# A gated linear recurrence and a quantised MLP on eight cores: five stored weight blocks in place of seven, and GpSimd's add behind VectorE's in down

## The edit

Of each unit of A, BC, FGU and FD only blocks 0, 1, 3, 4 and 6 are kept in DRAM. `PLACE` puts the seven blocks in the ring in the order 2, 0, 1, 3, 4, 6, 5, so that the five lie side by side. A later use loads the five (three and two), and VectorE forms blocks 2 and 5 in the ring with two subtractions (`resum`), called beside `assemble`, one unit ahead; TensorE waits for them at positions 2 and 5. Units of O keep seven blocks. In down VectorE adds the bank as soon as bank and residual tile are there, GpSimd adds ScalarE's copy behind it, in the order 11, 22, 12, and the stores wait for GpSimd; SyncE's order of loads and stores in down is changed with it.

```diff
+PLACE = (1, 2, 0, 3, 4, 6, 5)
...
-    cw = {"A": dram("cw_a", [8, P, 7, 1024], BF16, "Internal"),
-          "BC": dram("cw_bc", [16, P, 7, 1024], BF16, "Internal"),
+    cw = {"A": dram("cw_a", [8, P, 5, 1024], BF16, "Internal"),
+          "BC": dram("cw_bc", [16, P, 5, 1024], BF16, "Internal"),
...
+            elif pos in (2, 5):
+                t.wait_ge(v_re, 2 * d["n_re"] + (1 if pos == 2 else 2))
...
+        def resum(u):
+
+            if u >= len(units) or units[u]["asm"] or units[u]["st"] == "O":
+                return
+            d, n = units[u], 2 * units[u]["n_re"]
+            v.wait_ge(m_w[u % 2][0], 16 * (d["n_ld"] + 1))
+            consumed(v, u - 2, 0)
+            consumed(v, u - 2, 1)
+            tt(blk(u, 2), blk(u, 3), blk(u, 0), ALU.subtract).then_inc(v_re, 1)
+            v.wait_ge(v_re, n + 1)
+            tt(blk(u, 5), blk(u, 1), blk(u, 2), ALU.subtract).then_inc(v_re, 1)
...
                 assemble(u0 + q + 1)
+                resum(u0 + q + 1)
...
                 v.wait_ge(p_pos[1], mq + 1)
-                v.wait_ge(g_fk, 3 * n + 1)
+                v.wait_ge(m_fx[b][0], 16 * (n // 2 + 1))
                 out(t11, "b", v_y11)
                 v.wait_ge(p_pos[4], mq + 1)
-                v.wait_ge(g_fk, 3 * n + 3)
+                v.wait_ge(m_fx[b][2], 16 * (n // 2 + 1))
                 out(t22, "a", v_k3)
                 v.wait_ge(p_pos[5], mq + 1)
+                v.wait_ge(m_fx[b][1], 16 * (n // 2 + 1))
                 out(t12, "c", v_y12)
...
-                        s.wait_ge(g_fk, 3 * n + j - 1)
+                        s.wait_ge(g_fk, 3 * n + (0, -1, 1)[j])
...
                 g_.wait_ge(a_k[0], mq + 1)
-                g_.wait_ge(m_fx[b][0], 16 * (n // 2 + 1))
+                g_.wait_ge(v_y11, n + 1)
                 tt(S[:, t11], S[:, T_FK[3 * n % 2]], S[:, t11], ALU.add).then_inc(g_fk, 1)
+                g_.wait_ge(a_k5, mq + 1)
+                g_.wait_ge(v_k3, mq + 1)
+                tt(S[:, t22], S[:, T_FK[(3 * n + 2) % 2]], S[:, t22], ALU.add).then_inc(g_fk, 1)
...
-            c0, c1 = (0, 4) if sub == 0 else (4, 7)
+            c0, c1 = (0, 3) if sub == 0 else (3, 5)
...
-                q_.dma_start(dst[:, 2:7], src[:, 2:7, 0:sz]).then_inc(m_save[u % 2], 16)
+                q_.dma_start(dst[:, 2:5], src[:, 3:6, 0:sz]).then_inc(m_save[u % 2], 16)
...
-            q_.wait_ge((v_y11, v_y12, v_k3, v_y21)[j], m0 + step + 1 if j == 2 else n + 1)
+            q_.wait_ge((g_fk, g_fk, g_fk, v_y21)[j], (3 * n + 1, 3 * n + 3, 3 * n + 2, n + 1)[j])
...
-                for j in range(3):
-                    load_fx(ph, step + 1, j)
+                load_fx(ph, step + 1, 0)
                 store_y(ph, step, 0)
-                load_fx(ph, step + 1, 3)
                 if step % 2 == 1:
                     load(u + 2, 0)
+                load_fx(ph, step + 1, 2)
+                load_fx(ph, step + 1, 1)
+                load_fx(ph, step + 1, 3)
                 store_y(ph, step, 2)
                 store_y(ph, step, 1)
```

More of the change, by code:

```diff
@@ L54, in build_nc @@
           "FD": dram("dw_fd", [8, P, 4, 768], I32)}
-    cw = {"A": dram("cw_a", [8, P, 7, 1024], BF16, "Internal"),
-          "BC": dram("cw_bc", [16, P, 7, 1024], BF16, "Internal"),
+    cw = {"A": dram("cw_a", [8, P, 5, 1024], BF16, "Internal"),
+          "BC": dram("cw_bc", [16, P, 5, 1024], BF16, "Internal"),
           "O": dram("cw_o", [8, P, 7, 1024], BF16, "Internal"),
-          "FGU": dram("cw_fgu", [12, P, 7, 1024], BF16, "Internal"),
-          "FD": dram("cw_fd", [8, P, 7, 768], BF16, "Internal")}
+          "FGU": dram("cw_fgu", [12, P, 5, 1024], BF16, "Internal"),
+          "FD": dram("cw_fd", [8, P, 5, 768], BF16, "Internal")}
     c_xn = dram("c_xn", [P, 4, 4, L], BF16, "Internal")
@@ L153, in build_nc @@
     v_asm = sem("v_asm")
+    v_re = sem("v_re")
     v_st1 = sem("v_st1")
@@ L198, in build_nc @@
     n_ld = [0, 0]
-    n_asm = 0
+    n_asm = n_re = 0
     first_step = []
@@ L216, in build_nc @@
             units.append(dict(st=st, idx=idx, last=last, ends=ends, head=head, asm=asm,
-                              n_asm=n_asm, n_ld=n_ld[len(units) % 2], saves=0, sums=0))
+                              n_asm=n_asm, n_re=n_re,
+                              n_ld=n_ld[len(units) % 2], saves=0, sums=0))
             if asm:
                 n_asm += 1
-            else:
+            elif st != "O":
+                n_re += 1
+            if not asm:
                 n_ld[(len(units) - 1) % 2] += 1
@@ L256, in blk @@
     def blk(u, i, m=None, nk=8):
+        if units[u]["st"] == "O":
+            return RG[:, u % 2, i]
         if units[u]["st"] == "FD":
-            return RG[:, u % 2, i, 0:768]
+            return RG[:, u % 2, PLACE[i], 0:768]
         if m is None:
-            return RG[:, u % 2, i]
-        return RG[:, u % 2, i, 512 * m:512 * (m + 1)]
+            return RG[:, u % 2, PLACE[i]]
+        return RG[:, u % 2, PLACE[i], 512 * m:512 * (m + 1)]
     def consumed(e, u, sub):
@@ L891, in stage_bc @@
                 assemble(u0 + i + 1)
+                resum(u0 + i + 1)
                 if m == 1:
@@ L1008, in stage_fd @@
                     assemble(u0 + step // 2 + 1)
+                    resum(u0 + step // 2 + 1)
                 v.wait_ge(p_pos[6], mq + 1)
@@ L1097, in dve_program @@
                 assemble(u0 + 8)
+                resum(u0 + 8)
             elif st == "FGU":
@@ L1427, in raw @@
                         g_.wait_ge(v_asm, 5 * o["n_asm"] + 5)
-                g_.dma_start(RG[:, u % 2, 0:2, 0:sz], src[:, 0:2]).then_inc(m_raw[u % 2], 16)
+                    elif o["st"] != "O":
+                        g_.wait_ge(v_re, 2 * o["n_re"] + 2)
+                g_.dma_start(RG[:, u % 2, 1:3, 0:sz], src[:, 0:2]).then_inc(m_raw[u % 2], 16)
                 g_.dma_start(STG[:, u % 2, 0:sz], src[:, 2]).then_inc(m_raw[u % 2], 16)
@@ L1561, in stage_fd @@
                 g_.wait_ge(a_k[0], mq + 1)
-                g_.wait_ge(m_fx[b][0], 16 * (n // 2 + 1))
+                g_.wait_ge(v_y11, n + 1)
                 tt(S[:, t11], S[:, T_FK[3 * n % 2]], S[:, t11], ALU.add).then_inc(g_fk, 1)
+                g_.wait_ge(a_k5, mq + 1)
+                g_.wait_ge(v_k3, mq + 1)
+                tt(S[:, t22], S[:, T_FK[(3 * n + 2) % 2]], S[:, t22], ALU.add).then_inc(g_fk, 1)
                 g_.wait_ge(a_k[1], mq + 1)
-                g_.wait_ge(m_fx[b][1], 16 * (n // 2 + 1))
+                g_.wait_ge(v_y12, n + 1)
                 tt(S[:, t12], S[:, T_FK[(3 * n + 1) % 2]], S[:, t12], ALU.add).then_inc(g_fk, 1)
-                g_.wait_ge(a_k5, mq + 1)
-                g_.wait_ge(m_fx[b][2], 16 * (n // 2 + 1))
-                tt(S[:, t22], S[:, T_FK[(3 * n + 2) % 2]], S[:, t22], ALU.add).then_inc(g_fk, 1)
                 if step % 2 == 1:
@@ L1608, in load @@
             consumed(q_, u - 2, sub)
+            if o["st"] != "O" and not o["asm"]:
+                q_.wait_ge(v_re, 2 * o["n_re"] + 2)
             if o["asm"]:
@@ L1613, in load @@
                 stored(d)
-            c0, c1 = (0, 4) if sub == 0 else (4, 7)
+            if d["st"] == "O":
+                c0, c1 = (0, 4) if sub == 0 else (4, 7)
+                q_.dma_start(RG[:, u % 2, c0:c1], cw["O"][d["idx"]][:, c0:c1]
+                             ).then_inc(m_w[u % 2][sub], 16)
+                return
+            c0, c1 = (0, 3) if sub == 0 else (3, 5)
             sz = 768 if d["st"] == "FD" else 1024
-            q_.dma_start(RG[:, u % 2, c0:c1, 0:sz], cw[d["st"]][d["idx"]][:, c0:c1]
+            q_.dma_start(RG[:, u % 2, c0 + 1:c1 + 1, 0:sz], cw[d["st"]][d["idx"]][:, c0:c1]
                          ).then_inc(m_w[u % 2][sub], 16)
@@ L1638, in save @@
                 q_.wait_ge(m_raw[u % 2], 32 * d["saves"])
-                q_.dma_start(dst[:, 0:2], src[:, 0:2, 0:sz]).then_inc(m_sraw[u % 2], 16)
+                q_.dma_start(dst[:, 0:2], src[:, 1:3, 0:sz]).then_inc(m_sraw[u % 2], 16)
             else:
                 q_.wait_ge(v_asm, 5 * d["n_asm"] + 5)
-                q_.dma_start(dst[:, 2:7], src[:, 2:7, 0:sz]).then_inc(m_save[u % 2], 16)
+                q_.dma_start(dst[:, 2:5], src[:, 3:6, 0:sz]).then_inc(m_save[u % 2], 16)
         def load_x(n, second, f):
```

## What the kernel has to compute

```python
def layer(x):                                   # 8 x 4096 x 1024, float32
    h = layernorm(x)
    xn = rms_norm(h) * norm_w
    u = (xn @ in_w + in_b) * sigmoid(xn @ gate_w + gate_b)      # stage A, INNER = 2048
    b, c, d = u @ b_w.T + b_b, u @ c_w.T + c_b, u @ d_w.T + d_b # stage BC (d is folded into O)
    hs = scan(lambda h, b_t: a * h + b_t, b)                    # over the 4096 tokens
    x1 = x + h + ((c * hs + d) @ out_w.T + out_b)               # stage O
    z = layernorm(x1)
    f = silu(z @ wg.T) * (z @ wu.T)                             # stage FGU, HIDDEN = 3072, int32 weights / 127
    return x1 + f @ wd.T                                        # stage FD, "down"
```

## The kernel as it stood

| | |
|---|---|
| median of 3 runs | 3004.19 us (2952.53 to 3111.41) |
| the profiled execution's own time | 2944.97 us |
| its span on the slowest core | 2943.4 us (2913.3 to 2943.4 over the cores) |
| TensorE matmuls busy | 2657.3 us, 90% |
| VectorE, ScalarE, GpSimd busy | 56%, 31%, 31% |
| mean granted TensorE clock | 0.960 |
| moved by DMA | 569.03 MB, mean 193 GB/s |

### Its profile

How to read it: one execution, slowest core, us unless ns; L and a number is a source line. 1 busy time by engine, 2 the same in 40 slices (tenths; PEclk the granted TensorE clock), 3 DMA queues, 4 the chain that set the end, 5 groups by cost and what they waited for, 6 DMA issues and landing times.

```text
span 2943.4 us, 41683 instructions; the slowest of 8 cores (2913.3 to 2943.4 us)
## 1 busy us (share of the span) xinstructions
PE 2657.3 (90%) x11984; PEld 1173.0 (40%) x11984; DVE 1656.2 (56%) x2398; ACT 907.3 (31%) x1487; POOL 912.9 (31%) x783
## 2 busy tenths in 40 slices
PE   5859978899999985997897899999999999899998
PEld 2324433344444432433333344444444444343443
DVE  0467776745567448653883356674556745742542
ACT  2225312115311123531441243311531114331441
POOL 3004343512211115243654232351221123433333
PEclk9979989999999997998998899999999999999999
DMA  9969999884455757679658845677445576458227
GB/s 160 208 206 230 234 225 225 233 250 153 157 176 173 224 153 189 207 198 249 178 154 221 248 155 189 214 213 231 147 158 177 176 232 198 154 168 261 76 92 238
DMA packets 208556, 569.03 MB, mean 193 GB/s; under 512 B 19920, under 2 KB 64976, under 8 KB 187344
## 3 DMA queue, kind: packets, MB, share of 16 engines
q1 hardware_dynamic: 177504, 509.74, 54.8%
q0 software_dynamic: 30832, 56.63, 13.1%
HBM read 461.96 MB, written 160.96 MB: 212 GB/s over the span
## 4 chain that ended last, share of the span: by engine, by line
PE 63%; DMA 14%; DVE 10%; issue 6%; SPq 2%; POOL 2%; ACT 2%; DVEq 0%; POOLq 0%; ACTq 0%
PE pb L302 62%; DMA c_x<-s 3%; DMA c_w<-e 3%; DMA y<-s 2%; DVE ring L668 2%; DVE e L668 2%; DMA s<-c_x 2%; DMA f_d<-dw_d 2%; DVE s L668 1%; POOL s L1412 1%; SPq L1785 1%; DVE hfa L668 1%; DMA s<-x 1%; PE pb L340 1%; DVE xn2b L668 1%
## 5 line engine op out<-in xcount | busy, mean ns | idle before, releaser
L302 PE MATMUL pb<-u,ring 128*128 128x512 bf16 x4480 | 1007.5, 383 | 47.2 <-DVE ring L668 29.2
L302 PEld LDWEIGHTS pb<-u,ring 128*128 128x128 bf16 x4480 | 440.1, 99 | 592.0 <-issue 80.5
L668 DVE TENSOR_TENSOR s<-pb,s 128x512 f32<-128x512 f32 x608 | 413.8, 689 | 449.0 <-PE pb L302 391.0
L302 PE MATMUL pb<-xn,ring 128*128 128x512 bf16 x1792 | 402.9, 388 | 31.9 <-DVE xn L668 29.3
L302 PE MATMUL pb<-xn2a,ring 128*128 128x512 bf16 x1344 | 315.4, 395 | 66.8 <-DVE ring L668 31.8
L1111 ACT ACTIVATE s<-pb 128x512 f32<-128x512 f32 x320 | 188.8, 596 | 538.0 <-PE pb L302 512.6
L1412 POOL TENSOR_TENSOR s<-s 128x512 f32<-128x512 f32 x144 | 182.1, 1270 | 486.7 <-ACT s L1113 242.6
L302 PE MATMUL pb<-xn2b,ring 128*128 128x512 bf16 x1344 | 297.0, 380 | 15.8 <-DVE s L668 7.5
L1412 POOL TENSOR_TENSOR ch<-s 128x512 bf16<-128x512 f32 x96 | 131.8, 1374 | 486.6 <-DVE s L668 401.1
L302 PEld LDWEIGHTS pb<-xn,ring 128*128 128x128 bf16 x1792 | 177.9, 100 | 255.3 <-issue 67.8
L1113 ACT ACTIVATE s<-pb,s_bias 128x512 f32<-128x512 f32 x192 | 131.9, 687 | 439.9 <-PE pb L302 430.7
(11 more groups left out here) (129 smaller groups left out, 2256.5 us busy)
## 6 DMA issues: line engine op xcount, KB each, us to landing
ring<-cw_bc SPq DMA_DIRECT2D x48, 1024.0 KB, 5.8
ring<-cw_bc SPq DMA_DIRECT2D x48, 768.0 KB, 5.3
s<-c_x SPq DMA_DIRECT2D x142, 256.0 KB, 5.9
ring<-cw_o SPq DMA_DIRECT2D x32, 1024.0 KB, 6.4
c_x<-s SPq DMA_DIRECT2D x128, 256.0 KB, 7.2
ring<-cw_o SPq DMA_DIRECT2D x32, 768.0 KB, 6.9
ring<-cw_a SPq DMA_DIRECT2D x24, 1024.0 KB, 5.5
ring<-cw_fgu SPq DMA_DIRECT2D x24, 1024.0 KB, 5.4
```

The lines of the kernel that those rows point to most:

```text
L302: return t.matmul(out, lhsT, rhs, start=start, stop=stop, skip_group_check=True)
L668: return v.tensor_tensor(out, a, b, op)
```

## Forecast, written ahead of the run

TensorE, busy 90% of the span, was taken to bound the kernel. 24 + 12 + 5 - 12 = 29 us off about 2950 us gives 2921; with a few for spread, 2925 us was predicted, 8 times in 10 between 2880 and 2985.

## Measured

New time over old: 0.9891, so faster.

The changed kernel takes 2918.12 us (median of 4 runs, 2917.27 to 2921.89). The kernel before, run beside it, took 2952.24 us at best. The ratio is 0.9891, 95% interval 0.9862 to 0.9920: about 32 us less. (The ratios here leave out runs in which one die was held at a lower clock; with them the median of before is 2978.36 us.)

The account below looks back on a forecast made before the run.

Parts of the forecast that it names:

- the gain of smaller stores: Units that pair 0 forms: storing 1.25 in place of 1.75 MB takes 12 us off b and c, 5 off like units.
- the gain of the new order of adds: Down: VectorE's add no longer comes behind GpSimd's three adds, which takes 24 us off.
- 12 us for BC of pair 0: The 16 units of b and c, 310 to 565 us: 8.4 MB less, 37 us of transfer, gives 12 us off.
- 5 for the rest: The other units like those of b and c where pair 0 forms weights: 5 us off.
- only the part behind a late load shrinks: b and c of pair 0: TensorE waits mostly for VectorE's forming, of which only the part behind late loads shrinks.
- the 37.8 us of waiting for VectorE's add: Down: TensorE's 29 waits for line 996 over 32 steps, 1.3 us each, of which 24 us was to be won.
- The subtractions, 12 us forecast: Later uses: two subtractions in each of 104 loaded units, 144 us of VectorE, delay evictions behind the scans and add 12 us.
- forecast at 182 us: From 1740 to 1980 us: VectorE's busy time rises from 160 to about 182 of 240 us with 16 more units' work.
- the 0.69 us taken for them: Later uses: each of a loaded unit's two subtractions takes about 0.69 us of VectorE, 1.4 us a unit.
- The way to the other side: Subtractions ahead of evictions and scans: half reach TensorE (72 us), only down's 24 us is won, and the time is 2998 us.

## Looking back

### Why the prediction was right, and which of its steps were not

The sum was right: 29 us off were forecast (2925 us stated), 32 us came (2918 us, ratio 0.9891). That was partly luck: the gain of smaller stores was put 17 us too low (34 came) and the gain of the new order of adds 15 us too high (9 came), and the two errors cancelled. In this part the length of a stage is the mean over the eight cores, in one execution of each kernel; down 1 to 4 are the four runs of the down product, and forming is stages A and BC and the first gate-and-up pass of pair 0.

**The main cause** is the smaller store of the weights while pair 0 forms them. TensorE stands still there because of full DMA engines (95% busy from 310 to 565 us before): a raw load cannot start until its ring slot has been stored, VectorE cannot form the blocks until the load lands. With seven blocks stored again and everything else of the change kept, the kernel took 1.0050 of the time before (1.0010 to 1.0091), against 0.9891 for the change; with the five blocks stored in just as many transfers it kept 0.9902. With five blocks kept and down put back as it was, the mean span over the cores was 2909.2 us, so 20 of the 25 us between 2929.4 and 2904.3 came without the new order of adds. The stages that form weights went from 495 to 473 us on average over the cores, and the two runs of down that still share the DMA engines with stores from 204 to 192 us. Where the DMA engines had room, nothing was won: the second gate-and-up pass, which also stores two blocks less per unit, had them 65% busy before and took 176 us in both kernels.

**Smaller stores in the units that pair 0 forms, 17 us forecast: too low.** The prediction took 12 us for BC of pair 0 and 5 for the rest. BC alone gave 13.3 us (261.2 to 247.9), right in size; A gave 4.8 and the first gate-and-up pass 4.0. The term that was missing is down 1 and 2, 12 us, which was booked under the new order of the adds. The reasoning, that only the part behind a late load shrinks, held: TensorE's wait for formed blocks in BC fell from 29.2 to 23.2 us and did not vanish. That is half of the 12 us by which BC became shorter on the two cores read (264 to 252 us). Another 4 us is TensorE's own time: it was busy 222.5 us before and 218.5 after for as many matmuls, at a mean granted clock of 0.92 and 0.95. The prediction had no term for that.

**Down, 24 us forecast for VectorE's add ahead of GpSimd's: right for all of down, wrong in its cause.** Down shortened by 24.2 us in sum. But with five blocks kept and down put back as it was, it already shortened by 15.2 us; the new order of the adds brings 9 more, and made alone in the kernel before it gave 7.7. The step that failed is the one that read the 37.8 us of waiting for VectorE's add as time to be won in every run of down. In down 3 and 4 it was: there GpSimd's adds were the last to come, and the two went from 162 to 155 us by the new order alone. But only 12.5 of the 37.8 us lie there (in the kernel before, 2628 to 2943 us):

```profile
PE pb L302 <- DVE s L996: 12.5, 16, 2.3
```

The other 25.3 us lie in down 1 and 2, and there nothing was won. With the new order made alone in the kernel before, both stages together took 204.0 us against 204.2. TensorE now waits about as long for ScalarE's eviction of position 3 (line 1117 in the kernel before, 1118 in that run, 1147 in the changed kernel). In down 1, first the kernel before, then that run:

```profile
PE pb L302 <- DVE s L996: 15.0, 8, 6.7
PE pb L302 <- ACT s L1117: 1.4, 1, 1.4
```

```profile
PE pb L302 <- ACT s L1118: 16.7, 5, 5.6
```

What came last in down 1 and 2 of the kernel before was often the load of the residual tile: GpSimd waited for it 27.1 us in down 1 and 54.2 us in down 2. Down 2 of the kernel before (on this core from 1552 to 1663 us):

```profile
POOL s L1412 <- DMA s<-c_x: 54.2, 10, 12.7
ACT s L1117 <- POOL s L1412: 21.4, 4, 8.2
PE pb L302 <- ACT s L1117: 16.9, 3, 7.1
PE pb L302 <- DVE s L996: 10.3, 5, 3.5
```

And of the changed kernel:

```profile
POOL s L1442 <- DVE s L1023: 56.2, 16, 8.2
...
ACT s L1147 <- POOL s L1442: 26.4, 5, 10.9
PE pb L312 <- ACT s L1147: 20.9, 4, 9.7
DVE s L1023 <- DMA s<-c_x: 14.7, 8, 6.0
```

The load now holds VectorE, VectorE holds GpSimd's add, and that add holds the scratch tile that ScalarE needs for its copy of position 3, for which TensorE waits. In down 1 of the changed kernel the start of this chain is another load. VectorE waits little for the residual, but 18.0 us for the raw blocks from which it forms the next units, and GpSimd's add now stands behind VectorE:

```profile
DVE ring L680 <- DMA ring<-dw_fd: 12.3, 2, 6.8
DVE ring L680 <- DMA ring<-dw_fgu: 5.7, 1, 5.7
DVE s L1023 <- DMA s<-c_x: 2.1, 2, 1.2
```

So in both stages transfers come last (in the changed kernel the chain that ended last is DMA for 40% of down 1 and 63% of down 2), and the new order only changes who waits for them. What shortened down 1 and 2 was fewer bytes: they took 192.0 us with five blocks stored, with down put back as with down changed.

**The subtractions, 12 us forecast: too low, 17 to 22 us.** Without them the kernel took 0.9817 of the time before, 0.0074 less than with them, or 22 us; by the stages they cost 17 to 18 us. The mechanism was as forecast: VectorE's time in the stretch from 1740 to 1980 us was forecast at 182 us and is 182.8. Too small was the share that reaches TensorE. Nearly half of that lies in BC of pair 2, 8.1 us (211.0 to 219.1), where VectorE also normalises the next pair's input; TensorE waits 6.0 us for subtracted blocks there. The timeline of the changed kernel there (start, length, engine, instruction, idle before it and its releaser):

```profile
1801.85 1.99 POOL L1442 TENSOR_TENSOR e<-e 128x512 f32<-128x512 f32 x1
1802.44 0.81 PE L312 MATMUL pb<-u,ring 128*128 128x512 bf16 x3
1802.89 0.15 DVE L915 COPY s_h<-s 128x1 f32<-128x1 f32 x1
1803.14 2.06 DVE L680 TENSOR_TENSOR ring<-ring 128x1024 bf16<-128x1024 bf16 x2
...
1804.54 2.32 PE L312 MATMUL pb<-u,ring 128*128 128x512 bf16 x10 [1.29 <-DVE ring L680]
1805.11 1.28 DVE L867 TENSOR_TENSOR_SCAN s<-s_a,s_h,s 128x512 f32<-128x512 f32 x1
```

VectorE comes to the two subtractions at 1803.14, when TensorE is about to finish positions 0 and 1 of the very unit that they are for; TensorE then stands still for 1.29 us until block 2 is there. The call is written one unit ahead, but behind the scans and the normalising VectorE comes to it 3.5 us after TensorE began the unit (1799.64). A second kind of wait is for the evictions behind them (line 901: 3.9 us in that stage, 2.7 before). The subtractions are dearer than the 0.69 us taken for them, too: VectorE was 166 us longer busy for 208 of them, 0.80 us each. Both together take 2.06 us here, with an add of GpSimd running until 1803.84. By the Trainium skill, "SBUF — State Buffer", section "SBUF: two separate sides", a VectorE instruction with two inputs in SBUF and a GpSimd instruction that reads SBUF take their shared ports in turns, each for the whole instruction. The trace agrees, as GpSimd's overlap of 0.70 us is about what is over the 1.38 us of two undisturbed ones (0.68 us). Over the span 79 of the 296 such instructions from ring to ring took over 0.76 us, and a GpSimd instruction was running at the start of every one of them, against 14 of the other 217.

**The way to the other side** that was named, half of the subtractions' 144 us reaching TensorE (72 us), did not come: 17 to 22 us of VectorE's 166 us reached it.

### What to carry to other kernels

Bytes stored only for later uses cost most while they are formed, where stores, raw loads and the freeing of the buffers share full DMA engines. Recomputing two of seven blocks paid here by what it spared in that phase (34 us in forming and in the two runs of down beside it). The phases that now load less gained 3 us at most, and the subtractions cost some 20 us there. When a wait is taken out of a chain, ask for every stage what comes last there; where it is a load, the wait only moves to the next engine that needs the same tile. And a call placed one unit ahead in a program is not one unit ahead in time on an engine that runs late.

### What the runs showed of the hardware

In a few stretches a core's TensorE ran without a gap and yet slower. These windows are from the run that had only the changes in down, first core 2, then core 1: us busy (instructions) of TensorE, its weight loads, VectorE, ScalarE and GpSimd, then the granted clock, DMA's busy share and GB/s.

```profile
1690.00:1730.00 40.00, 40.00 (x154) 16.62 (x153) 17.50 (x30) 17.64 (x29) 11.16 (x9) 0.81 0.36 121
```

```profile
1690.00:1730.00 40.00, 40.00 (x187) 18.14 (x186) 21.07 (x38) 21.58 (x35) 12.68 (x10) 1.00 0.39 138
```

Core 2 made 154 matmuls in 40 us at a granted clock of 0.81, core 1 of the same die 187 at 1.00. TensorE of core 2 waited 1.4 us in all from 1640 to 1780 us, and the matmuls came evenly, every 0.26 us, so this isn't a mixture of its two levels of 1.2 and 2.4 GHz. Stage A of pair 2 took 113.8 and 117.6 us on cores 2 and 3, and 96.8 on core 4. In the run with five blocks kept and down put back, cores 0 and 1 had such a stretch (108.6 and 111.4 us). The Trainium skill, "TensorE: Matmul & The Clock Gate", section "Seeing it yourself", tells of a peak-current limiter that takes a whole die to 13/16 of the clock once three of its cores run dense matmuls, and holds it while that load lasts. The level agrees with 0.81. The rest does not: two of the die's cores had it while the other two ran at 1.00, and core 2 itself had a mean granted clock of 0.955 over a span in which all eight cores ran matmuls about 90% of the time. What sets it off stays open. It cost core 3 some 21 us in one stage (117.6 against 96.8), more than some of the effects told apart here; that is why the stages are compared by the mean over eight cores.
